# A two-layer network on one core: attention rebuilt on 32x32 blocks, expert tiles written out, and another order at the change of layers

## The chip, the core and the metric

The kernel runs on one core of a Trainium2 chip. Five engines work side by side, each through its own queue in program order: TensorE (PE, with its weight loads as PEld), VectorE (DVE), ScalarE (ACT), GpSimd (POOL) and SyncE (SP), which issues transfers. They wait for one another by counting semaphores: `wait_ge(s, n)` holds an engine until `s` has reached `n`. The metric is the device time of the program in microseconds; smaller is better.

## What is computed

The input `x` is 8 rows of 256 tokens of width 128, in fp32; a condition `cond_8` holds 8 numbers per row.

```
h0 = x @ (sum_g cond[g] * weight[g] * mask).T + bias       # one matrix per row
x1 = x + shared_ffn(h0) + sum over top-2 of 8 experts       # silu(g)*u, inner size 352
z  = sum over top-2 of 8 skills per ROW (gelu(g)*u @ d) + shared one    # inner size 512
y1 = LN(z + attention(z))                  # 4 heads of 32
y2 = LN(y1 + one expert of 8 per token, at most 256 tokens each, weighted by its gate)
out = x1 + y2
```

In the attention the sequence runs over the 8 rows and the "batch" over the 256 places, so each token sees 8 tokens. Layer 2's expert has no nonlinearity, so `w1` and `w2` are multiplied together once beforehand (`W12`).

## The kernel before

The program is five queues written by hand, with no scheduler. In order of time:

- **Layer 1, expert tiles** (about 56 to 158 us). Tokens are sorted by expert into `SLOT_TILES` = 39 tiles of 128. For each tile j, POOL gathers 128 rows (`xg`), PE turns them (`turn_x`), multiplies by gate and up (`gate_up`), turns the hidden rows (`turn_hid`, tile j-2) and multiplies by the down matrix (`down`, tile j-3, into bank 7). ACT applies silu and copies `hidT`; DVE copies `xgT`, forms `hidden` and copies the result to `ysb`, which SP stores to `y_rows`. Which expert a tile has is known only at run time. PE writes out tiles 0 to 3 and 36 to 38 and reads the expert's number with `expert_of` (a register load from `eslot`). Tiles 4 to 35 are a loop of 8 rounds of four tiles; in it one load a round fetches a word in which DVE has packed seven numbers (`words_i`), and register arithmetic takes them out. DVE and ACT have loops of their own over the same rounds. `down` waits, in the loop and after it, until DVE has copied the tile before out of bank 7 (`s_ye`).
- **Change of layers** (158 to 172 us). After the last down product (`s_D`), ACT rounds the first skills' weights to `w_hi` and `d_hi`, alternately, and DVE forms the rests `w_lo` and `d_lo`. These buffers lie over the expert weights of layer 1 (`wgu`, `wd`). PE computes `W12` and a small product with `b1w2`. POOL gathers each token's two results back from `y_rows`, four gathers a row of 256 tokens (`gather_results`); DVE adds them to `xs` (`x1_row`), PE turns the row (`turn_x1`), ACT and DVE split it into `x1T_hi` and `x1T_lo`, and the first product of the gated layer starts.
- **Gated layer ("gemma")**, 8 rows of six half-steps each (172 to 281 us): `gemma_gu` 12 matmuls, `gemma_down` 6, three matmuls for each product of split numbers.
- **Attention** (282 to 342 us), four blocks of four groups of 128 tokens. `qkv`, then `scores` (128x128 per group, masked by adding `mask`). DVE subtracts the maxima (`shift_scores`), ACT exponentiates, DVE sums (`denominators`), POOL scales (`pr`). Scores live in 32x32 blocks on the diagonal. DVE's `turn_probs` transposes each of the four 32-row strips into a block-diagonal array `pz`, which POOL has zeroed before; `values` multiplies it with the values, 16 matmuls of 128 rows by 32 columns with 128 moving columns, into bank 2 or 3, and ACT copies the bank to `attT` in one instruction (`values_out`). `project` adds z and the output projection; DVE's `residual` adds the bias and takes moments; POOL runs Newton steps (`scale_and_shift`); ACT normalises (`normalise1`; for the last block DVE does it); PE turns (`turn_y`), ACT scales (`y1T_out`), PE computes router logits (`router`), DVE copies them (`logits_out`).
- **Experts of layer 2 and the output** (342 to 408 us), bound by DVE and POOL; the change does not touch it.

`keep_warm` issues filler matmuls whose result nobody reads. POOL's addition of `n2_bc` to `x1g` (128x2048) stands behind the first `scale_and_shift`.

## Time and profile before

| what | us |
|---|---|
| median of 3 runs | 409.64 (408.01 to 415.35) |
| the profiled execution | 409.72 |
| its span, first to last instruction | 407.8 |
| PE busy | 344.2 |
| DVE busy | 263.2 |
| ACT busy | 197.5 |
| POOL busy | 194.8 |

A share of busy time is an average over stages with different limits. The stages have to be read one at a time: which engine is never idle, and which wait ends last. "[0.57 <-DVE pz L1668]" at a row's end means that the engine sat idle 0.57 us before it and that VectorE's write of `pz` ended that. A matmul instruction on fp32 data shows as two records. PE is TensorE's arithmetic, PEld its loading of stationary operands.

### The profile page before, as it was taken

How to read it: one execution, taken by the hardware profiler on the slowest of the kernel's cores; microseconds unless marked ns; L12 is line 12 of the kernel's file. 1: busy time of each engine (PE TensorE's matmuls, PEld its weight loads, DVE VectorE, ACT ScalarE, POOL GpSimd, SP SyncE). 2: the span in 40 equal slices, each digit the busy share in tenths (PEclk: the TensorE clock that was granted, in tenths of full speed). 3: DMA queues.
4: the chain of work that ended last, by engine and by line, in shares of the span. 5: the costliest groups of instructions: out<-in, count | busy, mean ns of one | idle time of the engine just before them, and what ended most of it. 6: DMA issues, size and time to landing. Idle time of an engine off the chain costs nothing.

```text
span 407.8 us, 7908 instructions
## 1 busy us (share of the span) xinstructions
PE 344.2 (84%) x2284; PEld 271.4 (67%) x2289; DVE 263.2 (65%) x668; ACT 197.5 (48%) x408; POOL 194.8 (48%) x249
## 2 busy tenths in 40 slices
PE   6899689999999999699999999998963579897810
PEld 2584457777777778599999999996652465632300
DVE  1539826555555555367788778864799726468894
ACT  1655133333333436257778787774831341455530
POOL 0507484343333401735778887463413720158852
PEclk9859799999999999989999999999996788999885
DMA  6999315211122210252645354503700000000001
GB/s 224 341 382 391 134 32 182 67 51 51 51 58 58 48 35 28 65 162 89 190 144 148 119 171 145 159 9 44 61 2 2 1 2 0 0 1 10 19 25 51
DMA packets 24878, 38.26 MB, mean 94 GB/s; under 512 B 4163, under 2 KB 17827, under 8 KB 24211
## 3 DMA queue, kind: packets, MB, share of 16 engines
q1 hardware_dynamic: 22035, 33.01, 26.8%
q0 software_dynamic: 2272, 4.66, 4.2%
q8 instruction: 14, 0.23, 0.2%
q10 hardware_dynamic: 544, 0.26, 0.2%
q14 instruction: 13, 0.11, 0.1%
HBM read 32.21 MB, written 5.70 MB: 93 GB/s over the span
## 4 chain that ended last, share of the span: by engine, by line
PE 60%; DVE 19%; POOL 6%; issue 5%; DMA 5%; ACT 2%; SPq 2%; DVEq 0%; POOLq 0%
PE bank L1017 7%; PE bank L1000 6%; PE bank L1001 6%; PE bank L1098 5%; PE bank L1100 5%; PE bank L1099 5%; PE bank L1009 3%; DVE pz L1668 3%; PE bank L1114 3%; PE bank L1117 2%; PE bank L1116 2%; DMA vecs<-in_vecs 2%; PE bank L953 2%; PE bank L1158 2%; DVE var_e L1347 2%
## 5 line engine op out<-in xcount | busy, mean ns | idle before, releaser
L490 POOL DMA_INDIRECT xg<-h_rows,slot_tok x39 | 37.0, 948 | 53.4 <-PE bank L990 47.0
L1098 PE MATMUL bank<-x1T_hi,w_hi 128*128 128x256 f32 x192 | 56.0, 292 | 0.8 <-DVE x1T_lo L1563 0.6
L1099 PE MATMUL bank<-x1T_lo,w_hi 128*128 128x256 f32 x192 | 55.0, 286 | 0.0
L1100 PE MATMUL bank<-x1T_hi,w_lo 128*128 128x256 f32 x192 | 55.0, 286 | 0.0
L507 POOL DMA_INDIRECT yg<-y_rows,pos_u x32 | 35.0, 1093 | 27.2 <-DMA y_rows<-ysb 18.6
L1575 DVE TENSOR_TENSOR hb_lo<-bank,hb_hi 128x512 fp32r<-128x512 f32 x48 | 33.1, 691 | 22.7 <-ACT hb_hi L722 21.2
L653 ACT ACTIVATE prod<-bank 128x352 f32<-128x352 f32 x39 | 18.1, 463 | 59.2 <-PE bank L1001 59.2
L722 ACT ACTIVATE hb_hi<-bank 128x512 fp32r<-128x512 f32 x48 | 28.7, 598 | 23.1 <-DVE bank L1593 14.5
L1098 PEld LDWEIGHTS bank<-x1T_hi,w_hi 128*128 128x128 f32 x192 | 37.5, 195 | 1.4 <-issue 1.3
L1099 PEld LDWEIGHTS bank<-x1T_lo,w_hi 128*128 128x128 f32 x192 | 37.6, 196 | 0.0
L1100 PEld LDWEIGHTS bank<-x1T_hi,w_lo 128*128 128x128 f32 x192 | 37.5, 195 | 0.0
L1267 PE MATMUL bank<-wbt,cw 128*128 128x512 f32 x64 | 31.0, 631 | 5.6 <-DVE acts L1759 5.6
L1017 PE MATMUL bank<-wd,prod 128*128 x234 | 33.4, 279 | 2.5 <-issue 1.9
L1478 DVE COPY xgT<-bank 128x128 f32<-128x128 f32 x39 | 11.4, 292 | 35.0 <-PE bank L990 35.0
L1017 PEld LDWEIGHTS bank<-wd,prod 128*128 128x128 f32 x234 | 29.2, 191 | 4.5 <-issue 4.5
L1000 PE MATMUL bank<-wgu,xgT 128*128 x78 | 30.7, 476 | 1.3 <-DVE xgT L1478 1.0
L694 ACT ACTIVATE acts<-bank 128x512 f32<-128x512 f32 x48 | 28.6, 595 | 4.1 <-PE bank L1100 3.4
L1001 PE MATMUL bank<-wgu,xgT 128*128 x78 | 29.4, 459 | 0.0
L515 POOL TENSOR_TENSOR w_lo<-wk,w_hi 128x1024 fp32r<-128x1024 f32 x7 | 16.9, 2411 | 25.0 <-ACT w_hi L688 25.0
L1114 PE MATMUL bank<-hb_hi,d_hi 128*128 128x256 f32 x96 | 27.5, 287 | 1.2 <-DVE hb_lo L1575 1.2
L1116 PE MATMUL bank<-hb_lo,d_hi 128*128 128x256 f32 x96 | 27.2, 283 | 0.0
L1117 PE MATMUL bank<-hb_hi,d_lo 128*128 128x256 f32 x96 | 27.1, 283 | 0.0
(265 smaller groups left out, 821.9 us busy)
## 6 DMA issues: line engine op xcount, KB each, us to landing
wk<-in_wexp SPq DMA_DIRECT2D x16, 512.0 KB, 4.3
w12in<-in_w SPq DMA_DIRECT2D x2, 2048.0 KB
wk<-in_wexp SPq DMA_DIRECT2D x16, 256.0 KB, 2.7
wgu<-in_wgu SPq DMA_DIRECT2D x1, 2816.0 KB, 16.1
y_rows<-ysb SPq DMA_DIRECT2D x39, 64.0 KB, 1.5
wd<-in_wd SPq DMA_DIRECT2D x1, 1536.0 KB, 14.0
xT<-in_xT SPq DMA_DIRECT2D x1, 1024.0 KB, 7.0
h_rows<-h0r SPq DMA_DIRECT2D x4, 256.0 KB, 3.2
```

Source lines behind the costliest of these rows:

```text
L490: nc.gpsimd.indirect_dma_start(out=xg[:, j % 4, :], out_offset=None, in_=h0_rows, in_offset=bass.IndirectOffsetOnAxis(ap=slot_tok[:, j:j + ...
L507: nc.gpsimd.indirect_dma_start(out=yg[:, b % 2, i, k, :], out_offset=None, in_=y_rows, in_offset=bass.IndirectOffsetOnAxis(ap=pos_u[:, k, ...
L1000: mm(bank[2 * r][:, 0:F0], xgT[:, r], wgu[:, bass.ds(e * (2 * F0), F0)], start=True, stop=True)
L1001: mm(bank[2 * r + 1][:, 0:F0], xgT[:, r], wgu[:, bass.ds(e * (2 * F0) + F0, F0)], start=True, stop=True).then_inc(s_G, 1)
L1017: last = mm(bank[7][:, 0:P], hidT[:, r, P * c:P * c + P], wd[:, bass.ds(e, 1), c, :].rearrange("p a d -> p (a d)"), start=(c == 0), stop=( ...
L1098: mm(o, w_hi[k][:, a:a + P], x1T_hi[:, par], start=True, stop=False)
L1099: mm(o, w_hi[k][:, a:a + P], x1T_lo[:, par], start=False, stop=False)
L1100: last = mm(o, w_lo[k][:, a:a + P], x1T_hi[:, par], start=False, stop=True)
L1114: mm(o, d_hi[k][:, a:a + P], hb_hi[:, hh % 2, n], start=(hh == 0 and c == 0), stop=False, skip_group_check=True)
L1116: mm(o, d_hi[k][:, a:a + P], hb_lo[:, hh % 2, n], start=False, stop=False, skip_group_check=True)
L1117: last = mm(o, d_lo[k][:, a:a + P], hb_hi[:, hh % 2, n], start=False, stop=(hh == 5 and c == 1), skip_group_check=True)
L1575: v.tensor_tensor(hb_lo[:, hh % 2], hid_bank[hh % 2][:], hb_hi[:, hh % 2].bitcast(F32), ALU.subtract).then_inc(s_hlo, 1)
```

## The change

- **Expert tiles** are written out on PE for all 39 tiles: one `expert_of` per tile, after `turn_x`, kept in a register until its `down`; loop, `words` and their arithmetic on DVE go. DVE, ACT, SP keep their loops.
- **Last down product** (tile 38) goes to bank 0 and does not wait for the copy of tile 37.
- **Early rounding**: ACT waits for the last gate and up product only (`s_G`), rounds the first `w_hi`, then copies the last `hidT`, then rounds the other two; `d_hi` follow after `s_D`. DVE forms the three `w_lo`, then the first row, then the three `d_lo`; PE waits for each where it uses it.
- **First row by tiles**: each 128-token tile of row 0 has its own gather semaphore (`s_y0`), is summed and turned by itself. PE gets filler products ahead of each, and also around the last down product of the gated layer.
- **Attention**: DVE transposes a whole block in one instruction of 128x512 into `turned`; `pz` and its zeroing go. `values` becomes 64 matmuls of 32x32 with 32 moving columns, output by strip s in banks 0 to 3; each block waits for the copies of the block before. `values_out` becomes four instructions of 128x128. Score banks alternate between 6 and 7. `turn_y(0)`, `normalise1(0)`, `residual(3)` change places, and POOL's `x1g` addition stands ahead of the scaling.

```diff
-            with pe.Fori(1, ROUNDS - 1) as jj:
...
-                        word = pe.value_load(words_i[0:1, bass.ds(jj, 1)], min_val=0, max_val=E ** 7 - 1)
-                    expert = lambda i: ((word >> (3 * i)) & (E - 1))
...
+            experts = [expert_of(0)]
+            for j in range(SLOT_TILES + 3):
...
+                    down(j - 3, (j - 3) % 2, j >= 4, experts[j - 3])
                 if j < SLOT_TILES:
+                    gate_up(j, j % 2, j >= 2, experts[j])
                 if j + 1 < SLOT_TILES:
                     turn_x(j + 1, (j + 1) % 4, True, (j + 1) // 4 + 1)
+                    experts.append(expert_of(j + 1))
...
+    down_bank = lambda j: 0 if isinstance(j, int) and j == SLOT_TILES - 1 else 7
...
-                if ring:
+                if ring and j < SLOT_TILES - 1:
                     pe.wait_ge(s_ye, j)
...
+            act.wait_ge(s_G, SLOT_TILES)
+            split_hi(0, 0, wk[0], first=True)
+            hidT_copy(SLOT_TILES - 1, (SLOT_TILES - 1) % 2, True)
+            split_hi(0, 1, wk[1], first=True)
+            split_hi(0, 2, wsh, first=True)
             act.wait_ge(s_D, SLOT_TILES)
...
-            pe.wait_ge(s_lo0, 6)
-            turn_x1(0, 0)
-
+            keep_warm(5, bank[4], mask_flat)
+            pe.wait_ge(s_x1h, 1)
+            pe.transpose(bank[6][:, 0:P], x1t[:, 0, 0], ident)
             pe.wait_ge(s_c8, 1)
             mm(bank[5][:, 0:D], K("repeat8")[0:E], c_e[:], start=True, stop=True).then_inc(s_c2p, 1)
+            keep_warm(2, bank[4], mask_flat)
+            pe.wait_ge(s_x1h, 2)
+            pe.transpose(bank[6][:, P:2 * P], x1t[:, 0, 1], ident).then_inc(s_x1p, 1)
+            pe.wait_ge(s_ye, SLOT_TILES)
+            pe.wait_ge(s_lo0, 3)
...
+            keep_warm(5, bank[6], mask_flat)
             gemma_down(B - 1, 5, False)
+            keep_warm(3, bank[6], mask_flat)
...
-                if blk >= 2:
-                    pe.wait_ge(s_ae, blk - 1)
+                else:
+                    pe.wait_ge(s_ae, SUB * blk)
                 for j in range(BLK):
                     g = BLK * blk + j
                     for h in range(H):
-                        a = HD * h
-                        last = mm(bank[2 + blk % 2][a:a + HD, P * j:P * j + P], vv[:, g, a:a + HD],
-                                  by_row(pz[:, blk % 2, H * j + h]), start=True, stop=True)
+                        for s in range(SUB):
+                            a, b = HD * h, HD * s
+                            last = mm(bank[s][a:a + HD, HD * j:HD * j + HD], vv[b:b + HD, g, a:a + HD],
+                                      turned[b:b + HD, blk % 2, H * j + h], start=True, stop=True)
...
-                for s in range(SUB):
-                    a = HD * s
-                    v.transpose(pz[a:a + HD, blk % 2, :, a:a + HD], pr[a:a + HD, blk % 2]).then_inc(s_pz, 1)
+                v.transpose(turned[:, blk % 2], pr[:, blk % 2]).then_inc(s_pz, 1)
...
+                for s in range(SUB):
+                    nc.scalar.activation(rows_of_s[:, :, s, :], bank[s][:, 0:P].rearrange("p (t n) -> p t n", n=SN), ACT.Identity,
+                                         bias=bqkv[:, 2:3]).then_inc(s_ae, 1)
```

**Order on PE, expert tiles.** Before, where a round of the loop begins (L1009 is `turn_hid`, L1049 the load of the packed word, L1017 `down`; ISA and REGISTER_ALU rows set up registers and addresses):

```order
L1009 MATMUL bank<-const,hid 128x128 x3
L1049 REGISTER_ALU
L1049 TENSOR_LOAD words_i
L1049 ISA x2
L1013 REGISTER_ALU
L1017 REGISTER_ALU
L1017 ISA
L1017 MATMUL bank<-wd,prod 128x128
```

After, at every tile (L992 is `turn_x`, L995 `expert_of`, L1011 `turn_hid`, L1019 `down`):

```order
L992 MATMUL bank<-const,xg 128x128
L995 TENSOR_LOAD eslot
L995 ISA x2
L1011 MATMUL bank<-const,hid 128x128 x3
L1019 ISA
L1019 MATMUL bank<-wd,prod 128x128
```

The load has moved from between `turn_hid` and `down`, once in four tiles, to between `turn_x` and `turn_hid`, once a tile; branch and register arithmetic are gone.

**Order on ACT, change of layers.** Before (L659 is `hidT_copy`, twice here for tiles 37 and 38; L688 rounds a gate and up matrix, L715 a down matrix):

```order
L653 ACTIVATE prod<-bank 128x352
L659 ACTIVATE prod<-bank 128x384 x2
L688 ACTIVATE w_hi<-wk 128x1024
L715 ACTIVATE d_hi<-wk 128x512
L688 ACTIVATE w_hi<-wk 128x1024
```

After (L656 is `hidT_copy`, L684 and L711 the roundings):

```order
L650 ACTIVATE prod<-bank 128x352
L656 ACTIVATE prod<-bank 128x384
L684 ACTIVATE w_hi<-wk 128x1024
L656 ACTIVATE prod<-bank 128x384
L684 ACTIVATE w_hi<-wk 128x1024
L684 ACTIVATE w_hi<-wsh 128x1024
L711 ACTIVATE d_hi<-wk 128x512 x2
```

One rounding of 128x1024 has moved ahead of the last `hidT_copy`, which the last down product waits for.

**Order on PE, attention.** Before, from the second block's values on (L1202 `values`, L1212 and L1216 `project`, L1229 `turn_y`, L1237 `router`):

```order
L1202 MATMUL bank<-pz,xs 32x128 x16
L1212 MATMUL bank<-const,xT 128x128 x4
L1216 MATMUL bank<-wo,wk 128x128 x4
L1229 MATMUL bank<-const,prod 128x128 x4
L1202 MATMUL bank<-pz,xs 32x128 x16
```

After, from the last block's values on (L1191 `values`, L1220 `turn_y`, L1201 and L1205 `project`, L1228 `router`):

```order
L1191 MATMUL bank<-acts,xs 32x32 x64
L1220 MATMUL bank<-const,prod 128x128 x4
L1201 MATMUL bank<-const,xT 128x128 x4
L1205 MATMUL bank<-wo,wk 128x128 x4
L1228 MATMUL bank<-wg,cw 128x8 x4
```

`turn_y(0)` has moved behind all four blocks' values; each `values` has 64 matmuls for 16.

## Rows read from the trace of the kernel before

**Rows 1.** Timeline (start us, duration us, what), expert tiles, PE.
```profile
66.38 0.76 PE L1000 MATMUL bank<-wgu,xgT 128*128 x2
...
139.87 0.83 PE L1017 MATMUL bank<-wd,prod 128*128 x6
...
142.16 0.83 PE L1017 MATMUL bank<-wd,prod 128*128 x6
...
148.12 0.76 PE L1000 MATMUL bank<-wgu,xgT 128*128 x2
...
149.01 0.14 PEld L990 LDWEIGHTS bank<-const,xg 128*128 128x128 f32 x1
149.30 0.27 PE L990 MATMUL bank<-const,xg 128*128 128x128 f32 x1
149.45 0.31 PEld L1009 LDWEIGHTS bank<-const,hid 128*128 128x128 f32 x3 [0.31 <-issue]
```

**Rows 2.** Timeline, change of layers.
```profile
155.82 0.93 PE L1017 MATMUL bank<-wd,prod 128*128 x6
155.94 0.49 ACT L659 ACTIVATE prod<-bank 128x384 f32<-128x384 f32 x1 [0.81 <-PE bank L1009]
...
157.33 0.93 PE L1017 MATMUL bank<-wd,prod 128*128 x6 [0.58 <-DVE ysb L1490]
...
158.30 1.06 ACT L688 ACTIVATE w_hi<-wk 128x1024 fp32r<-128x1024 f32 x1 [1.86 <-PE bank L1017]
...
168.99 0.75 DVE L1547 SCALAR_TENSOR_TENSOR half<-yg,pk,xs 128x128 f32<-128x128 f32 x2 [4.30 <-DMA yg<-y_rows,pos_u]
...
171.90 0.51 PE L1098 MATMUL bank<-x1T_hi,w_hi 128*128 128x256 f32 x1 [0.61 <-DVE x1T_lo L1563]
```

**Rows 3.** Timeline, one matmul of the gated layer at two moments.
```profile
175.63 0.28 PE L1098 MATMUL bank<-x1T_hi,w_hi 128*128 128x256 f32 x1
...
176.35 0.28 PE L1098 MATMUL bank<-x1T_hi,w_hi 128*128 128x256 f32 x1
```

**Rows 4.** Groups by line and shape, 296 to 320 us; busy us, mean ns.
```profile
L1668 DVE STREAM_TRANSPOSE pz<-acts 32x512 f32<-32x512 f32 x16 | 11.2, 701 | 0.4
L1657 DVE TENSOR_REDUCE den<-acts 128x16 f32<-128x512 f32 x3 | 2.1, 686 | 0.1
```

**Rows 5.** Timeline, attention: values and projection on PE.
```profile
299.17 0.81 PEld L1202 LDWEIGHTS bank<-pz,xs 128*32 128x32 f32 x32 [0.84 <-DVE pz L1668]
299.17 1.08 PE L1202 MATMUL bank<-pz,xs 128*32 128x128 f32 x32 [0.57 <-DVE pz L1668]
...
301.18 1.06 PE L1216 MATMUL bank<-wo,wk 128*128 128x128 f32 x8
...
319.78 1.48 PEld L1202 LDWEIGHTS bank<-pz,xs 128*32 128x32 f32 x32 [0.33 <-issue]
```

**Rows 6.** Timeline: a 128x128 copy, and POOL's long addition.
```profile
171.32 0.28 ACT L755 ACTIVATE c_ge<-bank 128x128 f32<-128x128 f32 x1
...
316.98 4.51 POOL L574 TENSOR_TENSOR x1g<-x1g,vecs 128x2048 f32<-128x2048 f32 x1
...
318.09 3.43 DVE L1347 TENSOR_SCALAR var_e<-mv 128x4 f32<-128x4 f32 x1
```

**Rows 7.** Timeline, end of attention.
```profile
323.95 0.69 DVE L1674 TENSOR_TENSOR wsh<-bank,vecs 128x512 f32<-128x512 f32 x1 [2.02 <-PE bank L1216]
...
330.72 1.64 ACT L806 ACTIVATE prod<-wsh,shift,rs 128x128 f32<-128x128 f32 x4
...
333.77 0.68 DVE L1674 TENSOR_TENSOR wsh<-bank,vecs 128x512 f32<-128x512 f32 x1
...
336.38 3.07 PE L886 MATMUL bank<-mask_b 128*128 128x512 bf16 x7 [0.23 <-issue]
...
339.68 0.66 PE L1229 MATMUL bank<-const,prod 128*128 128x128 f32 x4 [0.22 <-DVE prod L1369]
...
340.37 0.78 ACT L811 ACTIVATE cw<-bank,cols 128x512 f32<-128x512 f32 x1 [5.44 <-PE bank L1229]
```

124 lines of the change are left out of this document (51 added, 73 removed).

## The prediction

> **What bounds the kernel now.** I read the windows first, then the timeline of each stage that the change touches, then the chain that ended last. From 56 to 158 us PE bounds the expert tiles: in the loop a tile takes 2.29 us (from 139.87 to 142.16), with no gap on PE [rows 1]. From 172 to 279 us PE bounds the gated layer too, at 0.12 us a matmul (six steps from 175.63 to 176.35) [rows 3]. Between them lies a chain of single waits: last down product, copy, store, gathers, sums, turn, split [rows 2]. In the attention DVE is never idle from 296 to 316 us, and its largest group is the transposes into `pz`, sixteen of 0.70 us [rows 4]. Behind that, POOL's addition on `x1g` takes 4.51 us, and a tiny DVE operation that began under it took 3.43 us [rows 6]. From 342 us on nothing changes, so whatever is gained by the last `turn_y`, at 339.68 [rows 7], should be gained at the end.
>
> **Expert tiles: 6.0 us less.** From the gate product of tile 3 at 66.38 to that of tile 36 at 148.12 there are 33 tiles in 81.74 us [rows 1], where 33 x 2.29 would be 75.6. The surplus of 6.1 us is the beginnings of rounds, with branch and word load, and the way out of the loop. All of it is on PE, the bounding engine. What comes in is one register load a tile. In the written-out end of the old kernel there are two loads at the same place in a tile. There the turned tile's weights are loaded at 149.01 and its matmul starts at 149.30, but the next load, `turn_hid`'s, starts only at 149.45 and not with that matmul [rows 1]. The two loads cannot have begun before 149.01 was dispatched, so they take at least 0.22 each. With one fewer, the next load could start at 149.23 or before, ahead of 149.30. So I price one load at nothing, hidden under the gate product, and take 6.0. From both sides: if one load cost as much as two (0.15 late on 33 tiles) the gain is 1.1 us; at zero it is 6.1. The packed words that DVE no longer computes were made while it waited, and count for nothing. ACT and DVE keep their loops; in before they wait for PE at each round.
>
> **Last down product and early rounding: 0.6.** The last down product starts at 157.33 after 0.58 us of waiting for the copy of `ysb` [rows 2]. With bank 0 it could follow the one of 155.82, 0.7 behind, at 156.5. But the early rounding gets in its way: ACT had been idle 0.81 before the last `hidT_copy` at 155.94 [rows 2], so a rounding of 1.06 starts at 155.13 and ends at 156.19; the copy of 0.49 ends at 156.7, and the down product starts at 156.75. That leaves 0.6. Queued behind this are the store, all gathers, and `W12` on PE.
>
> **First row by tiles: 0.8.** DVE starts the sums at 168.99 when the fourth gather has landed, and the first gated product starts at 171.90 [rows 2], 2.91 later. The sums of two tiles take four operations (0.75 for the first two), then two turns. With the first tile done beforehand, two operations and one turn remain. Half of the four operations is about 0.7, a turn 0.1. The six splits that once were ready before now bring three `d_lo` behind the row; ACT's first gelu comes over 2 us after the row, so they are covered.
>
> **Clock: 1.5.** PE sits idle before the first row, and its first 18 matmuls, from 171.90 to 175.63, take 3.73 us; at the later pace of 0.12 they would take 2.16 [rows 2, 3]. DVE's wait of 4.30 ahead of the sums [rows 2] is the time in which PE runs out of work. Seven fillers of about 0.22 each (half of what seven cost at the low clock [rows 7]), the first turn and `c_e`'s product now lie in it, and none of them is late for the row, as they need only the first tile. I take 1.5; without them the gain is nil. The fillers in the tail of the gated layer fill pauses in which the clock was high anyway; I take nothing.
>
> **Attention: 2.4.** Transpose: a 128x512 reduction takes 0.69, while a transpose of only 32 partitions takes 0.70 for its 512 elements [rows 4]. Time goes by elements per partition, so one of 128x512 should cost 0.7; four strips' worth, 2.9, is the other bound, and 0.7 is the one the row speaks for. DVE loses 12 x 0.72 = 8.7 us, and the `x1g` addition gets out of the residuals' way. But now PE and ACT alternate. `values` of a block is 128 records instead of 32. In before 32 loads took 0.81, 25 ns each, and the matmuls ended 0.27 later [rows 5]. With 32 moving columns instead of 128 a record could be shorter; if the pace of 25 ns is that of issue, 128 take 3.2 and the block 3.5. Bounds are 1.1 (as before) and 14 us (rival 3). Four copies of 128x128 at 0.28 [rows 6] plus a bias are 1.4. The half of `project` that waits for them is 1.06 [rows 5]. As each block's products now wait for the copies of the block before, a block costs 3.5 + 1.4 + 1.06 + 0.15 of handing over = 6.1.
>
> The Trainium skill, "TensorEngine Tiling (Array Packing)", Instruction Overhead, says that each matmul has about 60 cycles of overhead, whatever its free dimension up to there; at the higher of the clock's two levels that would be an estimated 3.2 us for 128, the same as by the row, and it speaks against cutting products this small.
>
> The first block could start at 299.17 - 0.57 = 298.6 [rows 5]. The fourth then starts at 316.9 and ends at 320.4, its copies at 321.9. `normalise1(0)` now stands behind them: 1.64 [rows 7], 323.5. `residual(2)` waits for it (same buffer) and starts at 323.6, against 323.95 in before. From there to ACT's `normalise1(2)` lie 6.77 us, to 330.4; that ends at 332.0, the turn (0.66) at 332.8, the scaling (0.78) at 333.6, the router, eight records as in the projection, at 334.7. Then eight fillers stand ahead of `turn_y(3)`: 3.07 for seven at the low clock [rows 7], so 3.5; at the high one half. The turn comes at 336.4 or 338.2 instead of 339.68. I take the middle, 2.4. The other branch, `residual(3)`: turned block 324.2, projection 326.4, router and copy 327.7, then the 5.9 from 333.77 to 339.68, 333.6: not the last. So most of DVE's 8.7 us does not arrive.
>
> **Sum.** 6.0 + 0.6 + 0.8 + 1.5 + 2.4 = 11.3. The profiled execution took 409.7 (its span 407.8 and 1.9 around it), equal to the median of the runs, 409.64. That gives 398.4.
>
> **Rivals.**
> 1. The small matmuls run at the row's full pace per program matmul. 16 of them took 1.08, 67 ns each [rows 5]; 64 would take 4.3. For it: nothing shows that shorter columns help. Against: the loads came faster. Price 4 x 0.8 = 3.2 us, time 401.6. The Trainium skill, "TensorE: Matmul & The Clock Gate", "Wait — 56ns, not 53.3ns?", gives about 62 ns per MATMUL with hardware decode off; no run here shows which decode is on.
> 2. The tiles gain less: a register load shows on PE every tile, or straight code is not there when wanted. For it: the 0.15 of two loads. Against: the written-out tiles before ran without further gaps. With 1.1 instead of 6.0 the time is 403.3.
> 3. The other side: consecutive products of `values` go to the same 32 columns of the array from four strips of rows, where before they rotated over columns. If their loads don't overlap, a record costs the 0.11 that one load of 32 columns must last if 32 of them, about four at a time, fill 0.81 [rows 5], and a block 14 us: 4 x 10.6 = 42 us more, 441. It decides from 6.3 us a block on (11.3/4 above 3.5); there the whole gain is gone. Half that overlap, 50 ns, is just there.
> 4. The clock falls in the attention, since small products may not hold it up. In before the same 32 loads took 1.48 at the low clock [rows 5]; 128 take 5.9 and a block 6.3. Plus 11 us, time 409.6: no change. For it: the clock did fall here once PE had pauses. Against: PE is now busy five sixths of the stage.
>
> **How the numbers follow.** Forecast 0.52 (395 to 400.5, by the clock at the fillers, and 3.2 us if a record is faster), rival 1 0.16, rival 2 0.14, rival 3 and anything over 6.3 us a block 0.08, rival 4 0.06, a mixture of small losses 0.04. 8 in 10 lie from 395 to 407, which takes in rivals 1 and 2 together (406.5). Faster by over 2% (about what a measurement of this kernel can tell from no change) means under 401.4: the forecast, half of rival 1 and some of rival 2, 0.64. Slower by over 2%: rival 3, 0.08. The rest is 0.28.
>
> **What would show it.** Steps of 2.29 us from tile to tile without exception; no wait for `ysb` ahead of the last down product; the first 18 gated matmuls in 2.2 us; one DVE transpose of 0.7 a block; `values` at 3.5 us a block, and a period of 6.1 on PE; `residual(2)` about where it was relative to the start of the attention. A period over 8 us, or a transpose of 2.9, would make the prediction wrong.

## The result, and the profile of the changed kernel

The changed kernel takes 390.61 us in the median of ten runs (382.01 to 392.7), the kernel before 410.69 us (404.91 to 416.16); the ratio is 0.940, with a 95% interval of 0.932 to 0.948 (the ratio of the medians is 0.951). The forecast was 398.4 us, in a range from 395 to 407: faster was right, but the gain is 20 us instead of 11.3. The profiled execution of the changed kernel has a span of 389.0 us, against 407.8. The interval compares the faster executions of the two kernels with each other, and the profiled one of the changed kernel (390.84 us) is not among them.

Of its page, part 1 (busy time, share of the span, instructions) and from part 3 the first of the two queues that fetch code (packets, MB, share):

```profile
PE 341.8 (88%) x2681; PEld 271.5 (70%) x2687; DVE 250.8 (64%) x649; ACT 199.0 (51%) x420; POOL 191.1 (49%) x247
...
q8 instruction: 21, 0.34, 0.4%
```

TensorE is busy for 88% of the span, and code comes in 21 pieces of 16 KB (0.34 MB) on this queue, where the kernel before had 14. This comes back below.

Single executions of one kernel differ a lot (398.7 to 416.2 us for the kernel before, over all that were timed here), so I cut each trace at the same five places on TensorE: the first and last gate product of the expert tiles, the first gated product, the first q, k, v product, the first product with W12. The stretches in us, for the two kernels and two further executions of the changed one (told of below):

| kernel | front | tiles | to gated | gated layer | attention | rest | first tile to end |
|---|---|---|---|---|---|---|---|
| before | 57.4 | 95.8 | 18.7 | 110.1 | 60.15 | 65.7 | 350.4 |
| changed | 57.1 | 89.6 | 16.7 | 108.3 | 51.4 | 66.0 | 331.9 |
| changed, e4_all | 48.6 | 90.1 | 16.7 | 108.3 | 51.9 | 65.7 | 332.6 |
| changed, i2_changed_again | 48.8 | 90.1 | 16.7 | 108.4 | 50.9 | 65.8 | 331.9 |

The three executions of the changed kernel agree within 0.7 us from the first tile to the end and differ by 8.5 us in the 57 us ahead of it, which the change doesn't touch. So the last column is the measure for all experiments; whole times are given where several runs were timed. By it the change is worth 18.5 us: tiles 6.2, change of layers 2.0, gated layer 1.8, attention 8.8, less 0.3 in the rest. One caution: the three profiled executions in which the attention is as before (before, e1_tiles, e3_layers) have 60.15, 58.6 and 60.5 us for it, and the changed kernel's three have 50.9 to 51.9, so its share lies between 6.7 and 9.6.

**Tiles and last product.** The timeline of TensorE (start, duration, then idle time before and what ended it), in one of the last tiles and at the end of the tiles:

```profile
140.79 0.49 PE L1011 MATMUL bank<-const,hid 128*128 128x128 f32 x3
...
143.08 0.49 PE L1011 MATMUL bank<-const,hid 128*128 128x128 f32 x3
...
149.30 1.70 PE L1019 MATMUL bank<-wd,prod 128*128 x12
150.84 0.39 PE L1051 MATMUL bank<-w12in 128*128 128x128 f32 x2
```

From tile to tile 2.29 us, as the loop had inside a round [rows 1], now without the beginnings of rounds. Both last down products (L1019, x12) run without a wait from 149.30 on, and the product for W12 starts at 150.84; before, the last one waited 0.58 for the copy [rows 2].

**Change of layers.** The timeline of VectorE (the first operation of each tile's sum) and of TensorE (the first fillers, the first gated product):

```profile
158.41 0.35 DVE L1546 SCALAR_TENSOR_TENSOR half<-yg,pk,xs 128x128 f32<-128x128 f32 x1 [3.67 <-DMA yg<-y_rows,pos_u]
...
160.84 0.35 DVE L1546 SCALAR_TENSOR_TENSOR half<-yg,pk,xs 128x128 f32<-128x128 f32 x1 [0.53 <-DMA yg<-y_rows,pos_u]
```

```profile
160.15 1.03 PE L888 MATMUL bank<-mask_b 128*128 128x512 bf16 x4 [0.16 <-issue]
...
163.37 0.36 PE L1080 MATMUL bank<-x1T_hi,w_hi 128*128 128x256 f32 x1 [1.02 <-DVE x1T_lo L1554]
```

The first tile's sum starts 2.4 us ahead of the second's; before, all waited for the fourth gather [rows 2]. The gated products start at 163.37 and run at 0.12 us each from the second on, where before the first 18 took 3.73 us [rows 2, 3].

**Attention.** The timeline of TensorE: `values` (L1191), the second half of the projection (L1205), and at the stage's end a turn (L1220), a router (L1228), fillers (L888) and the last turn; then ScalarE's copies of `values`, VectorE's transpose and its `residual(2)`:

```profile
288.72 1.29 PE L1191 MATMUL bank<-acts,xs 32*32 32x32 f32 x128 [0.42 <-DVE acts L1660]
...
291.25 1.16 PE L1205 MATMUL bank<-wo,wk 128*128 128x128 f32 x8 [0.15 <-ACT wk L800]
292.34 1.29 PE L1191 MATMUL bank<-acts,xs 32*32 32x32 f32 x128
...
313.11 1.11 PE L1220 MATMUL bank<-const,prod 128*128 128x128 f32 x4 [0.93 <-ACT prod L808]
315.10 1.88 PE L1228 MATMUL bank<-wg,cw 128*128 128x8 f32 x8 [0.87 <-ACT cw L813]
317.21 3.19 PE L888 MATMUL bank<-mask_b 128*128 128x512 bf16 x7 [0.23 <-issue]
320.19 1.06 PE L1220 MATMUL bank<-const,prod 128*128 128x128 f32 x4
```

```profile
290.06 1.15 ACT L800 ACTIVATE wk<-bank,bqkv 128x128 f32<-128x128 f32 x4 [2.62 <-PE bank L1191]
```

```profile
290.89 0.70 DVE L1660 STREAM_TRANSPOSE acts<-acts 128x512 f32<-128x512 f32 x1
...
304.68 0.69 DVE L1666 TENSOR_TENSOR wsh<-bank,vecs 128x512 f32<-128x512 f32 x1 [2.51 <-ACT prod L808]
```

A block goes round in 3.6 us (288.72 to 292.34), not in 6.1: its 128 records take 1.29 us. (The 64 small products show as 128 records of the timeline.) The last turn (320.19) is 48.5 us behind the first q, k, v product at 271.68, where it was 57.7 before. Ahead of it stand seven recorded fillers that take 3.19 us, while VectorE's last normalising operation was done by 315.5.

### The profile page after: what moved, and what is told of

It reads as the page before. It is cut to its first block, busy times and chain, and to the rows that moved or that the text cites. A ratio compares the mean times of both kernels' runs of the same rounds, so it can differ in the third digit from the quotient of the medians.

```text
span 389.0 us, 8554 instructions
## 1 busy us (share of the span) xinstructions
PE 341.8 (88%) x2681; PEld 271.5 (70%) x2687; DVE 250.8 (64%) x649; ACT 199.0 (51%) x420; POOL 191.1 (49%) x247
## 4 chain that ended last, share of the span: by engine, by line
PE 65%; DVE 14%; POOL 6%; DMA 4%; issue 3%; ACT 3%; SPq 2%; DVEq 0%
PE bank L1019 7%; PE bank L1002 6%; PE bank L1080 6%; PE bank L1003 6%; PE bank L1081 6%; PE bank L1082 6%; PE bank L1011 3%; PE bank L1098 3%; PE bank L1101 3%; PE bank L1100 3%; DMA vecs<-in_vecs 2%; DMA x1g<-x_rows 2%; PE bank L955 2%; PE bank L1051 2%; PE bank L888 2%
## 5 line engine op out<-in xcount | busy, mean ns | idle before, releaser
L1080 PE MATMUL bank<-x1T_hi,w_hi 128*128 128x256 f32 x192 | 55.1, 287 | 1.1 <-DVE x1T_lo L1554 1.0
L1081 PE MATMUL bank<-x1T_lo,w_hi 128*128 128x256 f32 x192 | 54.3, 283 | 0.0
L1082 PE MATMUL bank<-x1T_hi,w_lo 128*128 128x256 f32 x192 | 54.3, 283 | 0.0
L1080 PEld LDWEIGHTS bank<-x1T_hi,w_hi 128*128 128x128 f32 x192 | 36.7, 191 | 1.7 <-issue 1.5
L1081 PEld LDWEIGHTS bank<-x1T_lo,w_hi 128*128 128x128 f32 x192 | 36.8, 192 | 0.0
L1258 PE MATMUL bank<-wbt,cw 128*128 128x512 f32 x64 | 29.4, 602 | 7.3 <-DVE acts L1752 7.3
L1019 PE MATMUL bank<-wd,prod 128*128 x234 | 32.5, 276 | 0.0
L1002 PE MATMUL bank<-wgu,xgT 128*128 x78 | 29.8, 464 | 1.1 <-DVE xgT L1469 1.0
L1003 PE MATMUL bank<-wgu,xgT 128*128 x78 | 29.4, 459 | 0.0
L1019 PEld LDWEIGHTS bank<-wd,prod 128*128 128x128 f32 x234 | 29.2, 192 | 0.2
L1258 PEld LDWEIGHTS bank<-wbt,cw 128*128 128x128 f32 x64 | 11.5, 190 | 22.9 <-DVE acts L1752 11.7
## 6 DMA issues: line engine op xcount, KB each, us to landing
wgu<-in_wgu SPq DMA_DIRECT2D x1, 2816.0 KB, 16.6
```

The source lines that it names most:

```text
L1002: mm(bank[2 * r][:, 0:F0], xgT[:, r], wgu[:, bass.ds(e * (2 * F0), F0)], start=True, stop=True)
L1003: mm(bank[2 * r + 1][:, 0:F0], xgT[:, r], wgu[:, bass.ds(e * (2 * F0) + F0, F0)], start=True, stop=True).then_inc(s_G, 1)
L1019: last = mm(bank[down_bank(j)][:, 0:P], hidT[:, r, P * c:P * c + P], wd[:, bass.ds(e, 1), c, :].rearrange("p a d -> p (a d)"), start=(c == ...
L1080: mm(o, w_hi[k][:, a:a + P], x1T_hi[:, par], start=True, stop=False)
L1081: mm(o, w_hi[k][:, a:a + P], x1T_lo[:, par], start=False, stop=False)
L1082: last = mm(o, w_lo[k][:, a:a + P], x1T_hi[:, par], start=False, stop=True)
```

## Experiments

The table repeats the measure of above, each from one profiled execution; where a kernel was also timed against the kernel before on the same chip, the two medians stand beside it; "att." is the stretch of the attention.

| run | front | gated layer | att. | first tile to end | median (before) |
|---|---|---|---|---|---|
| e1_tiles | 59.5 | 109.5 | 58.6 | 341.9 | 401.06 (407.14) |
| e2_attention | 60.8 | 109.2 | 54.5 | 343.8 | 402.09 (407.14) |
| e3_layers | 51.2 | 108.4 | 60.5 | 350.4 | 402.77 (407.14) |
| e4_all | 48.6 | 108.3 | 51.9 | 332.6 | 385.88 (407.14) |
| f1_orders | 56.8 | 108.3 | 54.5 | 334.9 | one run |
| f2_turn4 | 51.2 | 108.4 | 58.1 | 339.0 | 395.36 (407.00) |
| f3_no_fillers | 51.8 | 108.3 | 48.4 | 330.8 | 387.78 (407.00) |
| f4_front | 53.6 | 108.3 | 54.3 | 334.7 | 388.38 (407.00) |
| g1_twice | 55.4 | 108.3 | 65.8 | 345.9 | one run |
| g2_no_layer_fillers | 56.4 | 108.3 | 51.1 | 331.2 | one run |
| g3_addition_back | 51.7 | 108.3 | 54.4 | 334.9 | 391.26 (407.31) |
| g4_pauses_filled | 50.1 | 108.3 | 48.9 | 329.3 | 384.96 (407.31) |
| h1_wide | 48.6 | 108.3 | 53.0 | 333.8 | one run |
| h2_pauses | 48.6 | 109.6 | 47.7 | 329.8 | 383.51 (406.85) |
| h3_whole_row | 58.8 | 109.4 | 52.0 | 334.2 | one run |
| i1_pauses_and_layers | 57.4 | 108.3 | 47.1 | 327.5 | 386.77 (408.76) |
| i2_changed_again | 48.8 | 108.4 | 50.9 | 331.9 | 384.20 (408.76) |

### The three parts alone

Each part is put into the kernel before, as the diff has it, the others left as they were.

> The kernel before with the written-out expert tiles alone (every expert's number loaded one by one, no packed words); loop, bank of the last product, layer change and attention are as before. Theory A (the traces): the steps of 2.29 us without exception give about 6.3 us, 403.5. Rival B (the prediction's second): a load shows on the engine; 1.1 us, 408.6. Rival C: the gain is partly the clock's, and the layers behind give some of it back: 3 to 5 us.

> The kernel before with the rebuilt attention alone. Theory A: the distances read off the two traces (60.15 against 51.36 us from the start of the q, k, v products to the first product with W12) are the attention's own, so 8.8 us less, 401. Rival B: the prediction's 2.4 us is right for the attention and the rest came from the tiles and the clock ahead of it; 407.3. Rival C: more than 8.8 is there in executions whose clock is higher than in the one profiled: 11 to 14 us.

> The kernel before with the new change of layers alone (last down product in bank 0, early rounding, first row by tiles, the fillers on TensorE there and in the tail of the gated layer). Theory A (the traces): 0.7 for the last product, 1.3 from the W12 product to the first gated product, 1.8 in the first gated row: 3.8 us, 405.9. Rival B (prediction's terms): 0.6 + 0.8 + 1.5 = 2.9. Rival C: the fillers do nothing for the clock here and the gain stops at 2.

> The changed kernel itself, again, beside its three parts on the same chip. If the parts add up: the sum of the three gains, 19 us by the traces (ratio 0.954). If they don't, the surplus is what they give each other, the clock first: the ratio timed so far, 0.940, is 24.6 us, so 5 us or more would be in the surplus.

Ratios: tiles 0.977 (0.964 to 0.990), attention 0.979 (0.966 to 0.991), layers 0.986 (0.975 to 0.996). The medians are 6.1, 5.1 and 4.4 us under that of before, all together 21.3; the parts alone add up to 15.5, but with such intervals the surplus of 6 is not shown. The stretches say more. Tiles alone: 89.5 us instead of 95.8, theory A (its last column is 8.5 lower, but 1.6 of that lies in the attention, which was not edited). Layers alone: 96.0 us for the tiles, then 17.0 and 108.4, which is 3.4 us less, near A's 3.8; but that execution's own products with W12 began at a low clock, and the stretch behind them took 68.5 instead of 65.7 us, so nothing of it is left in this execution's sum. Attention alone: 54.5 us instead of 60.15, 5.6 of the expected 8.8. It missed 3 us, and its timeline of TensorE says where:

```profile
302.62 1.00 PE L1199 MATMUL bank<-acts,xs 32*32 32x32 f32 x95
305.01 0.42 PE L1199 MATMUL bank<-acts,xs 32*32 32x32 f32 x33 [1.39 <-issue]
305.36 1.98 PE L1209 MATMUL bank<-const,xT 128*128 128x128 f32 x8
```

In the first block 95 records run, then the engine is idle for 1.39 us with "issue" as releaser, and after that the projection runs at twice its duration (1.98 us for a half that takes 1.16 in the changed kernel). With this gap and the slow projection the first block takes 6.35 us instead of 3.62, which is 2.7 of the 3 us. Such gaps are the subject of the next runs.

### What a small product costs

f1_orders gives each block another order. In block 1 it keeps the strip of rows for four products in a row (not for sixteen, as the expectation has it) and changes the columns each time. The diff of `values`:

```
+                    pairs = {0: [(h, s) for h in range(H) for s in range(SUB)],
+                             1: [(h, s) for s in range(SUB) for h in range(H)],
+                             2: [(h, (h + s) % SUB) for s in range(SUB) for h in range(H)],
+                             3: [(h, s) for h in range(H) for s in range(SUB)] * 2}[blk]
+                    for h, s in pairs:
```

> The changed kernel with the 64 small products of a block in another order per block: block 0 as it is (the rows of the array change from product to product, its columns stay for four), block 1 with columns changing and rows staying for sixteen, block 2 with both changing each time, block 3 as block 0 but every product issued twice. Theory A (a record of 32x32 costs 9 to 10 ns because neighbours lie in different strips of rows): blocks 0 and 2 take 1.3 us, block 1 takes longer, near the 25 ns a record of before, 3.2 us; block 3 takes 2.6. Rival B (the shape of a record alone sets its price): 1.3 in blocks 0, 1 and 2, 2.6 in block 3. Rival C (the prediction's pace of 25 ns is a limit of issue that a short burst escapes): 256 records in block 3 take clearly more than twice the 1.3, over 4 us.

h1_wide changes the width of the moving operand alone, in blocks 1 and 2:

```
+                    wide = (1, 2, 4, 1)[blk]
...
+                                last = mm(bank[s][a:a + HD, 0:HD * wide], vv[b:b + HD, g, a:a + HD],
+                                          turned[b:b + HD, blk % 2, H * j:H * j + wide].rearrange("p a k -> p (a k)"),
```

> The changed kernel with as many products of values as before, but wider ones in two blocks: the moving operand has 32 columns in blocks 0 and 3 as it is, 64 in block 1 and 128 in block 2 (these two blocks are computed wrongly; nothing else changes). Theory A (the time of a record goes by its moving columns, as 1.08 us for 32 records of 128 columns did before, 34 ns each): 1.3 us for 32 columns, 2.2 for 64, 4.3 for 128. Rival B (a record has a fixed price of 10 ns and the old 25 to 34 ns had another cause): 1.3 us in all blocks. Rival C (the old price of a load, 25 ns, holds only with full use of 128 columns): 128 columns 3.2 to 3.5 us, 64 columns 1.3.

The timeline of TensorE of f1_orders (block 1 in two pieces, block 2, block 3 in two pieces), then of h1_wide (64 and 128 columns; its 32 took 1.29):

```profile
292.20 0.46 PE L1194 MATMUL bank<-acts,xs 32*32 32x32 f32 x34
292.83 1.00 PE L1194 MATMUL bank<-acts,xs 32*32 32x32 f32 x94 [0.18 <-issue]
...
296.17 1.29 PE L1194 MATMUL bank<-acts,xs 32*32 32x32 f32 x128
...
299.82 1.29 PE L1194 MATMUL bank<-acts,xs 32*32 32x32 f32 x129
303.42 1.34 PE L1194 MATMUL bank<-acts,xs 32*32 32x32 f32 x127 [2.31 <-issue]
```

```profile
284.55 1.48 PE L1196 MATMUL bank<-acts,xs 32*32 32x64 f32 x128
...
288.35 1.90 PE L1196 MATMUL bank<-acts,xs 32*32 32x128 f32 x128
```

The order makes nothing: 1.29 us in block 2, and 0.46 and 1.00 in block 1, where a gap of 0.18 parts it in two and each piece has the end of a last record of its own. So rival B holds, and with it the prediction's third rival, that products in the same columns might serialise, is out at any price. The width makes little: 1.29, 1.48 and 1.90 us, 10, 12 and 15 ns a record. None of the three theories for h1_wide had that. A record of 128 columns with 32 rows costs 15 ns, one with 128 rows cost 34 ns before (1.08 us for 32) [rows 5]. So the number of rows of the array that a record takes up counts for more here than its moving columns; whether that comes from the arithmetic or from the loads was not tested apart. Four records of 32 rows replace one of 128 rows, and the 128 of a block cost 1.29 us where the 32 cost 1.08.

Doubling block 3 in f1_orders gave 129 records in 1.29 us, a gap of 2.31 us with "issue" as releaser, and 127 in 1.34. g1_twice doubles all blocks:

```
-                for j in range(BLK):
+                for j in [j for j in range(BLK) for _ in range(2)]:
```

> The changed kernel with every small product of all four blocks issued twice, tile by tile. Theory A (a queue of ready records ahead of the engine: 128 run at 10 ns each because they were issued while TensorE waited, more than that go at the pace of issue, 25 to 28 ns): the second half of each block's 256 records shows a gap, a block of products takes 4 to 5 us instead of 1.3, and the period rises from 3.6 to about 6.5; 10 to 12 us more at the first product with W12. Theory B (the pace is 10 ns, and the gap of 2.31 us in the run with other orders was a single event of that place): 2.6 us a block, period 4.9, 5 us more. Theory C (the pace is 10 ns and issue keeps up when the records stand tile by tile, but the one in front waits for code): gaps at irregular places, their sum 3 to 8 us.

Its timeline of TensorE in the first two blocks:

```profile
286.47 1.70 PE L1191 MATMUL bank<-acts,xs 32*32 32x32 f32 x178
290.16 1.05 PE L1191 MATMUL bank<-acts,xs 32*32 32x32 f32 x78 [1.98 <-issue]
...
294.86 1.85 PE L1191 MATMUL bank<-acts,xs 32*32 32x32 f32 x162
298.86 1.00 PE L1191 MATMUL bank<-acts,xs 32*32 32x32 f32 x94 [2.16 <-issue]
```

Each doubled block has one gap, of 1.98, 2.16, 1.34 and 1.30 us, and what runs on either side of it runs at 10 ns. It comes after 178, 162, 145 and 129 records: each time 255 or 256 matmul records behind the one before (78, 16 of the projection, and 162), so at fixed places of the code and not after a fixed burst. That is neither A, a queue of ready records, nor B, but C's reason at regular places: as I read it, the engine waits for its code. The instruction queue fetched three pieces of 16 KB from 286 to 300 us, and in the whole execution 25 instead of 21 for 512 more matmul records, so 128 of them to a piece. The slices of the DMA view show a fetch at 287.8 and one at 296.5, about where the gaps begin, and TensorE goes on 2.4 us behind each; in f1_orders a fetch at 300.9 stands ahead of the gap that ends at 303.42. A fetch does not make a gap by itself: the one at 291.3 has none behind it, and the changed kernel fetches at 290.0, 293.0 and 296.5 without any. Why only every second piece comes late in g1_twice stays open. The attention went from 51.4 to 65.8 us.

### Where the transposes' time went

```
+                for _ in range(3):
+                    link(v.transpose(turned[:, blk % 2], pr[:, blk % 2]))
                 v.transpose(turned[:, blk % 2], pr[:, blk % 2]).then_inc(s_pz, 1)
```

> The changed kernel with DVE's transpose of a block done four times over (three extra of 0.70 us, each waited for), so that DVE has the sixteen transposes of the kernel before again; the sparse copy and the long products are not brought back. Theory A (a block goes round in 3.6 us on TensorE and ScalarE, DVE has 3 us of it): DVE becomes the bound at 5.1 to 5.3 us a block, and with its fourth transpose 6 to 8 us arrive at the first product with W12. Rival B (the prediction: most of DVE's 8.7 us does not arrive at the end): 0 to 3 us.

The timelines of VectorE and TensorE around the second block:

```profile
285.62 0.65 DVE L1652 TENSOR_REDUCE den<-acts 128x16 f32<-128x512 f32 x1
...
287.92 2.19 DVE L1661 STREAM_TRANSPOSE acts<-acts 128x512 f32<-128x512 f32 x3
...
290.78 0.64 DVE L1652 TENSOR_REDUCE den<-acts 128x16 f32<-128x512 f32 x1
```

```profile
295.89 1.29 PE L1191 MATMUL bank<-acts,xs 32*32 32x32 f32 x128 [1.21 <-DVE acts L1662]
```

VectorE is busy without a pause and goes round in 5.16 us (285.62 to 290.78); TensorE waits 1.21 us for it. The attention takes 58.1 us, 6.2 to 7.2 more than in the changed kernel: theory A. The ratio to the kernel before points the same way, 0.970 (0.962 to 0.977) against 0.954 (0.945 to 0.963) for the changed kernel in i2_changed_again. So 8.4 us on VectorE are worth 6 to 7 at the end, and the prediction's "So most of DVE's 8.7 us does not arrive" was wrong.

g3_addition_back moves POOL's addition on `x1g` back behind the first chain:

> The changed kernel with POOL's addition on x1g back behind the first chain of the attention. Theory A: it stands ahead of the chain for block 1 again, 4.5 us, and holds normalise1(1) and all behind it: 3 to 4.5 us more at the first product with W12 (51.4 to 51.9 us after the q, k, v products now). Rival B: ScalarE and TensorE are late there anyway at the low clock, and less than 1.5 us arrives.

Timelines of POOL and TensorE:

```profile
297.31 4.51 POOL L572 TENSOR_TENSOR x1g<-x1g,vecs 128x2048 f32<-128x2048 f32 x1
```

```profile
307.39 1.12 PE L1221 MATMUL bank<-const,prod 128*128 128x128 f32 x4 [3.78 <-ACT prod L809]
```

The second turn waits 3.78 us for `normalise1`, behind the chain that POOL started 4.51 us late. The attention takes 54.4 us, 2.5 to 3.5 more than in the three executions of the changed kernel. Theory A, at its lower end, and the ratio is 0.970 (0.961 to 0.978). The prediction named this move and gave it no price of its own.

### Fillers and the clock

f3_no_fillers drops the eight fillers ahead of the last turn:

```
-                    keep_warm(8, bank[2], mask_flat)
```

> The changed kernel without the eight fillers ahead of the last turn of the attention. Theory A: they stand between router(2) and the turn at the low clock, 0.43 us each, while DVE has been ready since 4 us: the turn comes 2.5 to 3.4 us sooner and all of it arrives, 17 us more than 331.9 - 2.9 = 329 us from the first expert tile to the end. Rival B: they raise the clock for what follows; without them the turn, router and the first products with W12 run at the low one, 2 to 3 us come back, and the time is the same or up to 1 us more.

The attention takes 48.4 us, 2.5 to 3.5 less, but the stretch behind it 67.5 instead of 65.7 to 66.0. The windows of TensorE of f3_no_fillers (busy, records, granted clock, DMA share, GB/s), in which the first products with W12 lie, show the lower of the clock's two levels, 1.2 GHz:

```profile
314.00:319.00 5.00, 5.00 (x13) 0.50 0.00 0
```

So both theories are half right: 1.1 to 1.8 us remain. g4_pauses_filled puts fillers into the pauses instead; h2_pauses leaves out those ahead of the first turn and at the change of layers, i1_pauses_and_layers only those ahead of the first turn. The diff of i1_pauses_and_layers against the changed kernel, in `turn_y` and `router`:

```
+                if q == 2:
+                    keep_warm(3, bank[2], mask_flat)
...
-                    keep_warm(8, bank[2], mask_flat)
+                    keep_warm(5, bank[2], mask_flat)
...
-                if q == NB - 1:
+                if q > 0:
                     keep_warm(3, bank[2], mask_flat)
```

> The changed kernel with fillers on TensorE moved into the pauses of the attention's second half: 14 in the 3.6 us ahead of the first turn, 3 each ahead of router(1), turn(2) and router(2), and 5 instead of 8 ahead of the last turn. Theory A: the granted clock stays up from the values on, the turns take 0.6 instead of 1.1 us, the routers 1.06 instead of 1.88, the projection 1.16 instead of 1.9, and the fillers ahead of the last turn 1.1 instead of 3.2: 4 to 6 us less at the first product with W12, with nothing given back behind; 327 us from the first expert tile to the end. Rival B: the clock falls in spite of them, as small steps of work don't hold it up, and the added fillers stand on the path at 0.43 us each: 1 to 4 us more. Rival C: the chain over VectorE, GpSimd and ScalarE sets the pace and only the last fillers count: 2 us less.

> The run with filled pauses, but without the 14 fillers ahead of the first turn (they began 2.7 us late behind a fetch of code and then ran into the path) and without the seven at the change of layers (which did nothing). Theory A: the first turn comes 33 us after the first q, k, v product as in the changed kernel (37.0 with the fillers), the later pauses still hold the clock, and the first product with W12 follows after 45.5 to 47.5 us (48.9 with them, 51.4 to 51.9 in the changed kernel); 0.3 us less at the change of layers; 326 to 328 us from the first expert tile to the end, ratio to before about 0.935. Rival B: without the 14 the clock is low when the turns come and three fillers in a pause don't raise it: 49 to 51 us.

> The last run's kernel with the seven fillers at the change of layers put back: of two executions of the same code without them one kept the clock in the first gated row (108.3 us from there to the q, k, v products) and one lost it (109.6). Theory A: with them the clock stays, 108.3, the attention takes 47.8 us as in the last run, and the first expert tile is 328.7 us from the end; about 3 us under the changed kernel beside it on the same chip. Rival B: the 0.3 us that the fillers delay the first gated product and a clock that falls anyway leave it where the last run was, 329.8, or above. Rival C: the spread of the kernel's first 57 us hides all of it, and the medians differ by under 1 us.

> The changed kernel itself beside it, for the comparison on one chip: 332 us from the first expert tile to the end, about 386 us in the median, and the pace of the attention as in its two profiled executions (51.4 and 51.9 us to the first product with W12).

The timeline of TensorE of g4_pauses_filled at the first turn, then of i1_pauses_and_layers at the third turn, router and last fillers:

```profile
297.23 4.61 PE L888 MATMUL bank<-mask_b 128*128 128x512 bf16 x13 [2.73 <-issue]
301.68 0.60 PE L1225 MATMUL bank<-const,prod 128*128 128x128 f32 x4
```

```profile
313.31 0.66 PE L1222 MATMUL bank<-const,prod 128*128 128x128 f32 x4 [0.54 <-ACT prod L808]
...
314.83 1.06 PE L1230 MATMUL bank<-wg,cw 128*128 128x8 f32 x8 [0.22 <-ACT cw L813]
315.75 1.24 PE L888 MATMUL bank<-mask_b 128*128 128x512 bf16 x5
```

In g4_pauses_filled the 14 fillers started only after 2.73 us of waiting for code and then took 4.61 us at the low clock: the first turn came 37.0 us behind the first q, k, v product instead of 33. The other pauses paid all the same, 48.9 us in all. The run gained 2.0 to 3.0 us, less than theory A's 4 to 6. Without the 14 it is 47.7 and 47.1 us (h2_pauses, i1_pauses_and_layers): a turn takes 0.66 us instead of 1.11, a router 1.06 instead of 1.88, and the last fillers, now five for eight, 1.24 instead of 3.19. i1_pauses_and_layers is 327.5 us from the first tile to the end, 4.4 less than the changed kernel beside it (331.9). In whole time this is not shown: 386.77 (379.74 to 389.46, ratio 0.945, 0.933 to 0.957) against 384.20 (382.52 to 392.05, ratio 0.954, 0.945 to 0.963). The fronts of the two profiled executions were 57.4 and 48.8 us, and rival C, the spread of the front, hides it.

g2_no_layer_fillers takes away the seven fillers at the change of layers, and h3_whole_row undoes the row by tiles with them:

> The changed kernel without the seven fillers at the change of layers (the eight in the tail of the gated layer stay). Theory A (the prediction's term for the clock): the first gated matmuls run at the low clock again, 1.5 to 1.8 us more from the first gated product to the q, k, v products (108.3 becomes about 110), and nothing else moves. Rival B: the first turn and the product for c_e, which now lie in this pause too, hold the clock alone: 108.3 as it is.

> The changed kernel with the first gated row taken whole again (sums of both tiles once all four gathers are in, both turns behind them, the down splits ahead of it, no fillers at the change of layers); the early rounding and the last product's bank stay. Theory A (the row by tiles gave both gains there): 1.2 us more from the last gate product to the first gated product (16.7 becomes 17.9 or more) and 1.8 more in the gated layer, as the pause of TensorE is long again and its clock falls: 110.1. Rival B: the clock's 1.8 came with the earlier gathers and tiles, not with the row: 108.3 stays.

The windows around the first gated product, of TensorE, in g2_no_layer_fillers and in h2_pauses (the same code up to there):

```profile
160.40:162.40 2.00, 0.33 (x1) 1.00 0.34 87
162.40:164.40 2.00, 1.97 (x16) 1.00 0.30 81
```

```profile
153.10:155.10 2.00, 0.33 (x1) 1.00 0.29 81
155.10:157.10 2.00, 1.97 (x11) 0.61 0.31 87
```

Without the fillers TensorE is busy 0.33 us of the 2 us ahead of the row in both executions; in one the clock stays at 1.00, in the other it falls to 0.61, and the gated layer takes 108.3 or 109.6 us. g2_no_layer_fillers alone would have said that they do nothing. With them, in all thirteen executions (the changed kernel's three, e3_layers and nine others), the layer takes 108.3 to 108.4 us; without the fillers or the row by tiles (before, e1_tiles, e2_attention, h3_whole_row) it takes 109.2 to 110.1. The row by tiles itself gives 0.9 us up to the first gated product (17.6 in h3_whole_row against 16.7), and with the fillers 1.1 in the gated layer, both under theory A's 1.2 and 1.8. The fillers have a small price: up to the first gated product g2_no_layer_fillers is 0.2 us quicker.

### The front of the kernel

f4_front adds three fillers ahead of the gate logits, where an execution with a front of 57.1 us waited 1.53 us and one with 48.6 waited 0.90:

```
+            keep_warm(3, bank[5], zeros)
             pe.wait_ge(s_gate, 16)
```

> The changed kernel with three fillers on TensorE ahead of the first gate logits, where it waits 0.9 to 1.5 us for ScalarE in the first 15 us of the kernel. Theory A: what sets the front of the kernel (0 to the first gate product of the expert tiles) to 48.6 or to 57.1 us in two executions of the same kernel is whether the granted clock falls to 0.5 after this pause; covered, it stays at 1.00 up to 57 us, the front takes 48.6 to 49.5 in every execution, and the median is about 382.5 against 386 to 390. Rival B: the fall does not hang on this pause (or another one brings it): medians and spread as before, 386 to 390.

The reason to try it are the windows of TensorE, first of the changed kernel (front 57.1), then of e4_all (48.6):

```profile
12.00:15.00 3.00, 1.92 (x8) 1.00 0.87 278
...
18.00:21.00 3.00, 3.00 (x11) 0.50 0.96 408
```

```profile
12.00:15.00 3.00, 2.40 (x9) 1.00 0.89 284
...
18.00:21.00 3.00, 3.00 (x24) 1.00 0.98 421
```

The clock is 0.50 from 18 to 27 us in one and 1.00 in the other, from equal code. With the added fillers it stayed at 1.00 there but fell elsewhere (to 0.66 from 45 to 50 us), and the front took 53.6 us; a ratio of 0.964 (0.944 to 0.985) shows no gain. Rival B. What decides the front in an execution stays open.

The run has a by-product. Its code is longer by three matmuls (six records) ahead of the attention, and the attention takes 54.3 us instead of 51 to 52, though nothing in it was edited. Its timeline of TensorE, then that of i2_changed_again in the third and fourth block:

```profile
293.12 1.19 PE L1192 MATMUL bank<-acts,xs 32*32 32x32 f32 x117 [0.18 <-issue]
...
296.86 0.71 PE L1206 MATMUL bank<-wo,wk 128*128 128x128 f32 x5 [0.71 <-issue]
...
300.70 0.25 PE L1192 MATMUL bank<-acts,xs 32*32 32x32 f32 x5 [1.95 <-issue]
```

```profile
288.88 1.14 PE L1191 MATMUL bank<-acts,xs 32*32 32x32 f32 x111 [0.16 <-issue]
...
292.73 1.27 PE L1191 MATMUL bank<-acts,xs 32*32 32x32 f32 x127 [0.17 <-issue]
```

In both the places are 128 records apart: in f4_front 117 of `values`, 8 and 3 of the projection, then 5 and 123; in the changed kernel 111, 16 and 1. The places of f4_front are six records earlier (after 11 of the third block, not 17), as many as were added. By the same count the next place of the changed kernel lies just behind its last `values`, in the wait for the first turn, which is where g4_pauses_filled waited 2.73 us for code. In f4_front it lies five records ahead of the end of `values`, and its 1.95 us hold up the copies. That the gaps are longer there (0.18, 0.71, 1.95) than in the changed kernel (0.16 and 0.17 at most) is not explained by the count. e2_attention, with other code ahead of the stage, lost its 3 us at such a gap too.

## Why the prediction was wrong

**Tiles, 6.0: right.** 6.2 us, and 5.7 in e4_all and i2_changed_again. After the first tiles the steps are 2.29, but not without exception: the profiled execution has one of 2.48 and one of 2.39 (from 65.8 on), the other two have 2.8, 2.5 and 2.39 there. One register load a tile is hidden. Rival 2 is out.

**Last product and early rounding, 0.6: right.** From the last gate product (57.4 + 95.8 = 153.2 before, 57.1 + 89.6 = 146.7 after) to the product for W12 it was 4.9 us and is 4.2. The feared clash with ScalarE did not come.

**First row by tiles, 0.8: right.** 0.9 in h3_whole_row. That "none of them is late for the row" was wrong by 0.2 us. **Clock, 1.5: right in size**, 1.8 against the one profile of before and 0.9 to 1.2 against e1_tiles, e2_attention and h3_whole_row, and in mechanism, the length of the pause. The first 18 products take 2.2 us, as the prediction had it. The fillers are not the source of it in every execution, but what makes it sure.

**Attention, 2.4: wrong, 8.8.** The step that failed is the size of one term: "if the pace of 25 ns is that of issue, 128 take 3.2 and the block 3.5." A block takes 1.29 us. I had bounds of 1.1 and 14 us and took a value of the middle, on the reading that time per record is dispatch; f1_orders, h1_wide and g1_twice show records at 10 ns each. The order of the chain stood. Its period was put together rightly: values, copies, second half of the projection, one behind the other; with 1.29 + 1.15 + 1.16 us it makes the 3.6 of the trace. The transpose took 0.70 us, as forecast. The first block was to start 16.6 us behind the first q, k, v product and did at 17.0. Three periods of 2.5 us less are 7.5, the last block's own products are 2.2 shorter too, and `residual(2)`, forecast at 41.6 us behind that product, came at 33.0, 8.6 earlier. From there to the last turn I had 12.8 to 14.6 us; it took 15.5, since a turn and a router ran at the lower clock (1.11 and 1.88 us for my 0.66 and about 1.1). The turn, forecast at 54.4 to 56.2 us behind the first q, k, v product, came at 48.5, 6 to 8 earlier.

From this followed the second error: "So most of DVE's 8.7 us does not arrive." It would be true only behind a period of 6.1 on TensorE. f2_turn4 shows that 6 to 7 of 8.4 do arrive.

The Trainium skill, "TensorEngine Tiling (Array Packing)", Instruction Overhead, has about 60 cycles of overhead for each matmul, whatever its free dimension up to there, and it had backed my 3.2 us. This case's traces do not agree, and the measurement decides: 10 ns a record of 32x32, in each of the three orders tried. Rivals 1, 3 and 4 are out: 64 products at 67 ns, the serialising, and a clock that falls in the first part (in the changed kernel it stayed at 1.00 until the last `values`). Rival 4 holds for the second half, from 304 us on, where the clock is 0.50 in most windows; i1_pauses_and_layers prices that with its fillers at 4.4 us.

**The range** was too narrow on its low side. With 1.1 us a block, the bound that I had written down, the same sum gives 6.1 - 2.4 = 3.7 us a block, four times 2.4 us less, 388.8. I gave 395 as the low end, with 3.2 us allowed for a faster record where the bound gives 9.6, so the bound of the unknown cost was not carried into it. By the stretches the change is worth 18.5 us, by medians of the three comparisons 20.1, 21.3 and 24.6. By the stretches what is beyond 18.5 would be front, which took 57.4 us in the one profiled execution of before and 48.6 to 58.8 in those of the changed kernel and the runs made from it. Whether the change shortens the front in the mean, or the runs fell so, is open.

## What to carry to other kernels

Cutting a product into four smaller ones in different strips of rows cost TensorE little here (1.29 us a block for 1.08) as long as its code was there; the price is code, one 16 KB piece for 128 records and up to 2.7 us of waiting when a piece comes late in a busy stretch. Where a term has far bounds and everything else in the sum is a chain through it, the sum should be worked out at both bounds, and the range should hold both. Compare stretches that begin at the same instruction before comparing whole times, and look at more than one execution before calling a filler useless.

## What the runs showed of the hardware

- A matmul record of 32 rows by 32 columns takes 10 ns (128 in 1.29 us); with 64 moving columns 12, with 128 columns 15; with 128 rows and 128 moving columns it took 34.
- TensorE stops at fixed places of its code: gaps of 1.3 to 2.2 us every 255 or 256 matmul records in g1_twice, of 0.18 to 1.95 every 128 in f4_front, 2.73 in g4_pauses_filled, with TensorE going on 2.4 to 2.5 us behind a 16 KB fetch in the three cases looked at. Three more matmuls far ahead moved the places by six records, and the unedited attention took 2.4 to 3.4 us longer.
- With 0.33 us of work in 2 us the granted clock of the next 2 us was 1.00 in one execution and 0.61 in another of the same code.
- In the front, equal code ran at a granted clock of 0.50 or 1.00 from 18 to 27 us, and the first expert tile came at 57.1 or 48.6 us.
